# Quantizing the weights of a feed-forward layer: rounding by conversion, low halves from TensorE, two kinds of tiles mixed

**Profiler page.** The page is one execution under the profiler, slowest core; times in us unless marked ns, Lnnn a source line. Parts: engine busy times, 40 slices in busy tenths (PEclk is TensorE's granted clock), DMA queues, the critical chain, the costliest instruction groups (busy, mean ns, idle before and its releaser), DMA issues. The chain is left out here.

```text
span 1391.6 us, 20448 instructions
## 1 busy us (share of the span) xinstructions
PE 1205.7 (87%) x7247; PEld 1043.9 (75%) x7247; DVE 1028.5 (74%) x1934; ACT 638.9 (46%) x1147; POOL 315.8 (23%) x278
## 2 busy tenths in 40 slices
PE   6799995896689981797489999999999999999858
PEld 5688884664468871565379998999989999999746
DVE  4577773998568869893468787887878788887744
ACT  4577772566211102332345555554645555554411
POOL 2566663764000000000402121121111112120012
PEclk9799997996789995999599999999999999999968
DMA  5000001422000002000210111010101111000011
GB/s 197 1 1 0 0 1 33 138 83 74 8 1 0 0 0 82 0 0 5 75 35 27 39 37 42 24 54 14 41 25 39 39 31 46 24 32 1 1 24 61
DMA packets 25782, 46.34 MB, mean 33 GB/s; under 512 B 2928, under 2 KB 9584, under 8 KB 25696
## 3 DMA queue, kind: packets, MB, share of 16 engines
q1 hardware_dynamic: 23104, 36.75, 8.5%
q0 software_dynamic: 2592, 8.46, 2.1%
HBM read 40.29 MB, written 4.92 MB: 32 GB/s over the span
## 5 line engine op out<-in xcount | busy, mean ns | idle before, releaser
L548 POOL TENSOR_TENSOR PTl<-PT,PTh 128x512 fp32r<-128x512 f32 x64 | 82.1, 1284 | 62.7 <-ACT PTh L476 62.7
L1853 DVE TENSOR_TENSOR QT1l<-T,QT1h 128x512 fp32r<-128x512 f32 x64 | 95.0, 1484 | 1.4 <-ACT QT1h L1783 1.4
L1825 ACT ACTIVATE ATh<-ps 128x512 fp32r<-128x512 f32 x64 | 38.3, 598 | 108.7 <-PE ps L1749 108.7
L1806 ACT ACTIVATE E<-ps 128x512 f32<-128x512 f32 x64 | 38.2, 598 | 101.9 <-PE ps L32 101.9
L1777 ACT ACTIVATE SW<-ps 64x512 f32<-64x512 f32 x128 | 75.9, 593 | 13.7 <-DVE T L1837 11.2
L30 PE MATMUL ps<-XTh,Wi0h 128*128 128x256 f32 x256 | 76.1, 297 | 2.5 <-PEq L1479 2.4
L1636 POOL TENSOR_TENSOR Wi1l<-stage,Wi1h 128x768 fp32r<-128x768 f32 x16 | 29.4, 1840 | 206.6 <-ACT Wi1h L1631 206.6
L30 PE MATMUL ps<-XTh,Wi1h 128*128 128x256 f32 x256 | 75.0, 293 | 0.0
L31 PE MATMUL ps<-XTl,Wi0h 128*128 128x256 f32 x256 | 73.4, 287 | 0.0
L32 PE MATMUL ps<-XTh,Wi0l 128*128 128x256 f32 x256 | 73.2, 286 | 0.0
L30 PE MATMUL ps<-V1h,Ph 128*128 128x130 f32 x256 | 68.2, 266 | 5.1 <-DVE Pl L1904 5.1
(11 more groups left out here) (352 smaller groups left out, 4275.8 us busy)
## 6 DMA issues: line engine op xcount, KB each, us to landing
stage<-in_Wqkv SPq DMA_DIRECT2D x32, 384.0 KB, 3.3
stage<-in_Wo SPq DMA_DIRECT2D x32, 256.0 KB, 2.5
wdrows<-w_down_quantized SPq DMA_DIRECT2D x1, 2560.0 KB, 9.8
ctx_in<-in_ctx SPq DMA_DIRECT2D x8, 256.0 KB, 5.1
X<-in_x SPq DMA_DIRECT2D x1, 2048.0 KB, 10.5
w_down_quantized<-H SPq DMA_DIRECT2D x8, 256.0 KB, 2.3
out_x<-X SPq DMA_DIRECT2D x8, 256.0 KB, 2.0
wq_in<-in_L_xattn_Wq SPq DMA_DIRECT2D x1, 1024.0 KB, 12.6
```

The costliest lines, as they stand in the source:

```text
L548: pool.tensor_tensor(by_group(PTs[1], g), by_head(PT[:, g % 2]), by_group(PTs[0], g).bitcast(F32), ALU.subtract).then_inc(pt_lo, 1)
L1825: act.activation(AT[0][:, u], psA.rearrange("p (j n) -> p j n", j=J1), ACT.Copy).then_inc(S["at_hi"], 1)
L1853: dve.tensor_tensor(QT[1][:, at], T[:], QT[0][:, at].bitcast(F32), ALU.subtract)\
```

**Timings so far.**

| what | value |
|---|---|
| time, median of 3 runs | 1393.07 us (1392.87 to 1394.49) |
| the profiled execution | 1393.37 us, span 1391.6 us, mean granted clock 0.926 |
| PE / DVE / ACT / POOL busy over the span | 1205.7 / 1028.5 / 638.9 / 315.8 us |
| window 258 to 278 us (up tiles, gathers of both kinds): PE / DVE / ACT / POOL, clock | 16.70 / 19.55 / 12.73 / 17.27 of 20 us, 1.00 |
| window 278 to 298 us (up tiles): the same | 18.53 / 19.80 / 13.89 / 14.96 of 20 us, 1.00 |
| window 298 to 316 us (the last up tiles): the same | 15.59 / 17.79 / 11.87 / 8.29 of 18 us, 1.00 |
| window 350 to 356 us (the next function begins): the same | 4.26 / 2.84 / 1.19 / 0.00 of 6 us, 0.50 |

**Task.**

```
def _int4_block_qdq(w):                       # blocks of 16 along a row
    wb = w.reshape(out, C // BLK, BLK)
    s = jnp.maximum(jnp.max(jnp.abs(wb), axis=-1, keepdims=True) / 7.0, 1e-08)
    q = jnp.round(jnp.clip(wb / s, -8.0, 7.0)) * s
...
Wg = _quant_w(w_gate, ri_in, SELECT)          # 1376 x 512, columns picked by ri_in
Wu = _quant_w(w_up, ri_in, SELECT)            # 1376 x 512
gate = A @ Wg.T * g
up = A @ Wu.T * g
h = jax.nn.silu(gate) * up
Am, gm = _quant_act(h, ri_mid, SELECT)        # middle features picked by ri_mid
Wd = _quant_w(w_down, ri_mid, SELECT)         # 512 x 1376
y = Am @ Wd.T * gm
```

**Modification.** VectorE's scaling writes 32-bit integers, so that the conversion of its output does the rounding; ScalarE converts back to float in one pass instead of two, and the clip is left out. The low half of an up tile is no longer subtracted by VectorE: TensorE adds minus the high half to the result in PSUM with a matmul by a negated identity matrix, and ScalarE copies what is left. The order of the tiles is five up tiles, then the 12 down tiles with 15 up tiles among them, and at the end two up tiles; the down tiles go column block by column block. The gathers of down tiles begin one step earlier and have one semaphore per column block.

```diff
+        minus = sb("p_minus", [P, P], F32R)
...
-        units = ups + [("down", r, c, n) for r in range(0, D, P) for c, n in IC]
-        UP = len(ups)
...
+        downs = [("down", r, c, n) for c, n in IC for r in range(0, D, P)]
+        FIRST, END = 5, 2
+        units, mixed = list(ups[:FIRST]), len(ups) - FIRST - END
+        for i, unit in enumerate(downs):
+            units.append(unit)
+            units += ups[FIRST + i * mixed // len(downs):FIRST + (i + 1) * mixed // len(downs)]
+        units += ups[-END:]
...
                 def scale(n):
-                    pool.wait_ge(S["clipped"], n + 1)
+                    pool.wait_ge(S["whole"], n + 1)
...
                 for s in range(LAST):
-                    if s + 2 < UP:
-                        gather_rows(s + 2)
-                    if 2 <= s < 2 + len(IT):
-                        gather_down(s - 2)
+                    if s < len(units) and is_up(s) and ups_before(s) + 2 < len(ups):
+                        gather_rows(ups_before(s) + 2)
+                    if 1 <= s < 1 + len(IT):
+                        gather_down(s - 1)
                     if 3 <= s < len(units) + 3:
                         scale(s - 3)
...
                 def turn_out(n):
-                        pe.wait_ge(S["out_hi"], n - 2)
-                        if n - 3 < UP:
-                            pe.wait_ge(S["out_lo"], n - 2)
-                    if n < UP:
+                        if is_up(n - 3):
+                            pe.wait_ge(S["out_lo"], ups_before(n - 3) + 1)
+                        else:
+                            pe.wait_ge(S["out_hi"], n - 2)
+                    if is_up(n):
                         for k in range(KC):
-                            last = pe.transpose(bank_out(n)[:, k, 0:rows], Q[0:rows, n % NQ, k * P:(k + 1) * P],
-                                                ident[0:rows, 0:rows])
+                            last = pe.matmul(bank_out(n)[:, k, 0:rows], Q[0:rows, n % NQ, k * P:(k + 1) * P],
+                                             ident[0:rows, 0:rows], start=k == 0, stop=k == KC - 1, is_transpose=True)
...
+                def subtract_hi(n):
+                    _, m, r, rows = units[n]
+                    pe.wait_ge(S["out_hi"], n + 1)
+                    pe.matmul(bank_out(n)[:, :, 0:rows], minus[:], W[m][0][:, :, r:r + rows], start=False, stop=True,
+                              skip_group_check=True).then_inc(S["rest_psum"], 1)
+
+                for s in range(LAST + 1):
+                    if s < len(units) and is_up(s):
                         turn_in(s)
+                    if s > BACK and is_up(s - BACK - 1):
+                        subtract_hi(s - BACK - 1)
                     if 1 <= s <= len(units):
                         reorder(s - 1)
-                    if s >= BACK:
+                    if BACK <= s < LAST:
                         turn_out(s - BACK)
...
-                def round_(n):
+                def as_float(n):
                     v = V[0:rows_of(n), n % NV, 0:width_of(n)]
                     act.wait_ge(S["scaled"], n + 1)
-                    act.activation(v, v, ACT.Copy, bias=ROUND_INT).then_inc(S["shifted"], 1)
-                    act.wait_ge(S["shifted"], n + 1)
-                    act.activation(v, v, ACT.Copy, bias=-ROUND_INT).then_inc(S["rounded"], 1)
+                    act.activation(v, v.bitcast(I32), ACT.Copy).then_inc(S["whole"], 1)
+
+                def take_rest(n):
+                    _, m, r, rows = units[n]
+                    act.wait_ge(S["rest_psum"], ups_before(n) + 1)
+                    act.activation(W[m][1][:, :, r:r + rows], bank_out(n)[:, :, 0:rows], ACT.Copy).then_inc(S["out_lo"], 1)
...
-                for s in range(LAST):
-                    if s < UP:
+                for s in range(LAST + 1):
+                    if s < len(units) and is_up(s):
                         split_hi(s)
-                    if s >= BACK:
+                    if s > BACK and is_up(s - BACK - 1):
+                        take_rest(s - BACK - 1)
+                    if 2 <= s < len(units) + 2:
+                        as_float(s - 2)
+                    if BACK <= s < LAST:
                         take(s - BACK)
-                    if 2 <= s < len(units) + 2:
-                        round_(s - 2)
...
-                    dve.tensor_tensor(blocks(V[0:rows, n % NV, 0:w]), blocks(bank_w(n)[0:rows, 0:w]), bcast(r, BLK),
-                                      ALU.mult).then_inc(S["scaled"], 1)
...
-                def clip(n):
-                    dve.tensor_scalar(v, v, INT4_MAX, -INT4_MAX - 1, ALU.min, ALU.max).then_inc(S["clipped"], 1)
-
-                def take_lo(n):
-                    dve.tensor_tensor(W[m][1][:, :, r:r + rows], bank_out(n)[:, :, 0:rows],
-                                      W[m][0][:, :, r:r + rows].bitcast(F32), ALU.subtract).then_inc(S["out_lo"], 1)
...
+                    dve.tensor_tensor(blocks(V[0:rows, n % NV, 0:w].bitcast(I32)), blocks(bank_w(n)[0:rows, 0:w]),
+                                      bcast(r, BLK), ALU.mult).then_inc(S["scaled"], 1)
+
+                for s in range(len(units) + 1):
+                    if s < len(units) and is_up(s):
                         split_lo(s)
+                    if s >= 1:
+                        scale_down(s - 1)
```

More of the change, by code:

```diff
@@ L764, in ffn0_prepare_weights @@
         bm, sc, rs = (sb("p_" + n, [P, NV, NB]) for n in ("bm", "sc", "rs"))
-        names = ("idx_loaded ri_loaded pid_ready pick_ready down_gathered in_psum in_hi in_lo w_psum bm_ready "
-                 "sc_ready rs_ready scaled shifted rounded clipped w_ready out_psum out_hi out_lo out_rest as_float eps_added rstd_ready")
+        minus = sb("p_minus", [P, P], F32R)
+        names = ("idx_loaded ri_loaded pid_ready pick_ready minus_ready in_psum in_hi in_lo w_psum bm_ready sc_ready rs_ready "
+                 "scaled whole w_ready out_psum out_hi rest_psum out_lo out_rest as_float eps_added rstd_ready")
         S = {n: sem("p_" + n) for n in names.split()}
         gathered, stored = [sem(f"p_gathered{q}") for q in range(NR)], [sem(f"p_stored{q}") for q in range(NS)]
+        down_gathered = [sem(f"p_down_gathered{c}") for c in range(len(IC))]
         ups = [("up", m, r, rows) for m in range(2) for r, rows in IT]
-        units = ups + [("down", r, c, n) for r in range(0, D, P) for c, n in IC]
-        UP = len(ups)
-        rows_of = lambda n: units[n][3] if n < UP else P
-        width_of = lambda n: D if n < UP else units[n][3]
+        downs = [("down", r, c, n) for c, n in IC for r in range(0, D, P)]
[5 more added lines that the diff above has]
+        units += ups[-END:]
+        is_up = lambda n: units[n][0] == "up"
+        ups_before = lambda n: sum(u[0] == "up" for u in units[:n])
+        downs_before = lambda n: n - ups_before(n)
+        rows_of = lambda n: units[n][3] if is_up(n) else P
+        width_of = lambda n: D if is_up(n) else units[n][3]
         slices = lambda n: [(m - units[n][2], m // P, w) for m, w in IT if units[n][2] <= m < units[n][2] + units[n][3]]
-        bank_in = lambda n: ps[:, n % 2, :].rearrange("p (k n) -> p k n", k=KC)
+        bank_in = lambda n: ps[:, ups_before(n) % 2, :].rearrange("p (k n) -> p k n", k=KC)
         bank_w = lambda n: ps[:, 2 + n % 3, :]
@@ L790, in _ @@
                 count = [0] * NS
-                for n in range(UP, len(units)):
+                for n in range(len(units)):
+                    if is_up(n):
+                        continue
                     _, r, c, width = units[n]
-                    whole = width // P
+                    whole, q = width // P, downs_before(n) % NS
                     sp.wait_ge(S["out_hi"], n + 1)
                     sp.dma_start(w_down[c:c + whole * P, r:r + P].rearrange("(i p) d -> p i d", p=P),
-                                 out[:, n % NS, 0:whole * P].rearrange("p (i d) -> p i d", d=P))\
-                        .then_inc(stored[n % NS], 16)
+                                 out[:, q, 0:whole * P].rearrange("p (i d) -> p i d", d=P)).then_inc(stored[q], 16)
                     rest = width - whole * P
@@ L800, in _ @@
                         sp.dma_start(w_down[c + whole * P:c + width, r:r + P],
-                                     out[0:rest, n % NS, whole * P:(whole + 1) * P]).then_inc(stored[n % NS], 16)
-                    count[n % NS] += 2 if rest else 1
+                                     out[0:rest, q, whole * P:(whole + 1) * P]).then_inc(stored[q], 16)
+                    count[q] += 2 if rest else 1
                 for q in range(NS):
@@ L814, in gather_rows @@
                 def gather_rows(n):
-                    _, m, r, rows = units[n]
+                    _, m, r, rows = ups[n]
                     if n >= NR:
@@ L826, in gather_down @@
                                             bass.IndirectOffsetOnAxis(ap=idx[0:w, m:m + 1], axis=0))\
-                        .then_inc(S["down_gathered"], 16)
```

(98 more changed lines are left out.)

**Predicted.** VectorE was taken to bound the weight stage's up steps, TensorE's queue after the change. Mixing 8 us, drain 2 to 3 us and clock 2 us summed to 13 us less: 1380 us, range 1368 to 1388.

**Outcome.** New time over old: 1.0032, so close to no change.

The changed kernel takes 1398.32 us (median of 7 runs, 1396.13 to 1401.02) against 1394.38 us of the kernel before in the same comparison (1392.31 to 1394.76). The ratio is 1.0032 with a 95% interval of 1.0021 to 1.0044: slower by 0.3%, where 1% faster had been forecast. The profiled execution took 1398.39 us, with a span of 1396.6 us, 5.0 us more than before (1391.6 us).

A forecast was written before the change was run, and what follows sets the result against it.

The forecast's parts named there:

- the mixing: Weight stage: a down tile's transposes behind an up tile run at full clock; pair 4.9 instead of 5.8 us, 8 us gained.
- the drain: End of the weight stage: it ends on up tiles without a store behind it, gaining 2 to 3 us.
- the clock: Start of the next stage: it may begin at a clock above 0.50, gaining 2 us.
- VectorE's share of an up step falls to about 2.7 us: Up steps: VectorE loses the clip (0.60 us) and low half (0.69 us) per tile, leaving about 2.7 us.
- Alone, up steps gain next to nothing, about 3.4 to 3.5 us: Up steps, 3.49 us before: the limit moves from VectorE to TensorE's queue, which waits for ScalarE's copy; 3.4 to 3.5 us.
- The way named to the other side: Each of 22 up steps takes 4.2 us: 16 us lost against 12 gained, 1397 us; chance of slower 0.07.

**Why the prediction was wrong.**

The forecast was 1380 us, 13 us less than before; the kernel got 0.3% slower (1398.32 against 1394.38 us). Two things ate the gain, and neither stood in the sum. They overlap, and in the changed kernel each is worth 10 to 11 us when it is mended alone; the first is called the main one because it also undoes the rounding by itself, without the ring.

**Main cause: the block scale collides with GpSimd.** VectorE's multiply-and-maximum on 32 numbers a row took 0.18 us in the kernel before and 0.70 us in the changed one, 17.4 us over the stage. It ends just after GpSimd's scaling of another tile does (332.62 behind 332.59 us). The clip that went had kept the two apart: GpSimd had waited for it, and so started as the block scale behind it ended (330.77 against 330.78 us). With a reduction in place of that one instruction (0.22 us, also while GpSimd is at work) the changed kernel took 1387.89 instead of 1398.32 us. With the rounding alone changed in the kernel before, the block scale took 0.70 us and the kernel 1393.68 us, no gain at all; with the reduction the same kernel took 1381.61 us. So the new rounding, a clip and a pass of ScalarE less, was worth 11 to 12 us, and the collision took all of it. The Trainium skill, page "SBUF — State Buffer", section "SBUF: two separate sides", has the rule: VectorE and GpSimd share a port pair as an exclusive lock, and between a VectorE instruction in a 2-port mode and a GpSimd instruction, whichever starts first holds it for its whole length. The trace agrees: an instruction of 0.18 us lasted until GpSimd's 1.06 us were over (287.70 behind 287.66 us). That it ran in such a mode is read from its waiting; no row names the mode. The page "VectorE: DVE Perf Modes", section "The perf-mode tier table (the rule you actually need)", gives `tensor_reduce` no such mode; that the reduction was not held up (220 ns beside GpSimd's scaling) agrees too.

**Second cause: the subtracting matmul closes a ring.** It waits for ScalarE's copy, which stands behind a conversion that waits for VectorE, which waits for TensorE's reordering, which stands behind the subtracting matmul of the step. One turn takes 5.99 us for two tiles. Putting the copy ahead of the conversion in the changed kernel gave 1386.92 us, moving the subtracting matmul behind the reordering 1389.89 us, and giving the low halves back to VectorE 1390.24 us. As the block scale lies on the ring, the two causes overlap: the copy ahead of the conversion gives 11.4 us and the reduction 10.4 us alone, together 15.5 us (1382.81 us). The first figure holds part of the other cause, as the block scale fell to 0.43 us there; with the block scale short in both kernels, opening the ring gives 5.1 us (1387.89 to 1382.81 us). Together they make up for the 3.9 us lost and give 11.9 us of gain against before, close to the 13 us of the forecast. That is luck: the forecast had it from the mixing, the drain and the clock, while the runs show it as the gain of the rounding, which without mixing and without the subtracting matmul gave 11.3 us.

Point by point:

- "VectorE's share of an up step falls to about 2.7 us": **wrong**, and the first step that failed. The row of the block scale was taken at its old length, though the clip ahead of it went away. By the prediction's own numbers, 19.80 of 20 us of a step of 3.49 us less 1.29 us, the share would be 2.2 us; the five instructions that stay add up to 2.6 us in the trace of before (0.69, 0.68, 0.18, 0.35 and 0.69 us), so 2.7 us was fair at the old length. The measured 0.70 us of the block scale makes it 3.1 us.
- "Alone, up steps gain next to nothing, about 3.4 to 3.5 us": right in size (3.42 us with the tiles unmixed), and wrong as a verdict on the change. The 3.49 us came from one of the longer steps: the mean of before was 3.22 us. The step was held up by the collision and the ring; with both mended, an up tile takes 2.95 us unmixed.
- "A mixed pair takes 4.9 instead of 5.8 us, so mixing brings 8 us": **wrong**, and the step that decided, as the largest term of the sum. The wait of TensorE was followed back to the copy, but not further to what stands ahead of the copy in ScalarE's program. The pair took 6.0 us, where one up and one down tile of before took 5.5 us (3.22 and 2.27 us), not 5.8. The clock did rise as forecast (granted 0.96 against 0.75 from 300 to 340 us), but the ring set the pace, and unmixing the changed kernel made it 4.4 us faster (1393.93 us). Even with both causes mended the mixing brought nothing: 1380.49 us mixed, 1381.08 us unmixed, with 4.9 and 4.8 us for a pair. So the 4.9 us can be reached, but without the mixing too.
- "The drain is 2 to 3 us shorter": 0.3 us. From the last scaling to the next function it took 8.3 us before (342.21 to 350.53) and 8.0 us after (347.31 to 355.35); the store is gone from it, but two up tiles drain in turn through copy, subtraction and copy.
- "The next function gains 2 us from a higher clock": nothing. It took 25.7 and 25.8 us, and its first 6 us ran at a granted clock of 0.50 as before: in the drain TensorE still waits.
- The way named to the other side, subtraction, copy and rounding chaining up, with 1397 us: right in kind, and too low in its chance. That its number is near the measured 1398.32 us is luck: it was priced for up steps of 4.2 us, which no run shows (3.42 us unmixed); the time was lost in the mixed pairs, and in a collision that it did not name.

**What to carry to other kernels.**

An instruction that is taken away also took time from whoever ran beside it: before a short VectorE instruction is put into a sum at its old length, look at which GpSimd instruction it will now meet, and if it must meet one, look for a form that does not wait (here a reduction in place of a multiply with two constants: 1393.68 to 1381.61 us). When a matmul is made to wait for another engine's result, follow that engine's program order back until the chain ends or comes round to TensorE, and put the matmul behind the work that does not need it. Price each part of a change alone before it is counted as gain: here mixing two kinds of tiles cost 4.4 us with the ring and brought nothing without it, the subtracting matmul brought nothing that a run shows, and the rounding gave all the gain that a run shows.

**What the runs showed of the hardware.**

- The wait for GpSimd is shown as busy time, not as idle time: the block scale of 32 numbers appears with 701 ns, with 1.0 us of idle time in front of all 28. It is seen only by comparing the mean with that of another kernel, or by looking for the GpSimd instruction that ends with it.
- It is the whole rest of the GpSimd instruction that is paid (332.62 behind 332.59, 287.70 behind 287.66 us), so the same VectorE instruction cost 701, 431, 587 and 442 ns in four kernels that differ in order alone or in who makes the low halves.
- VectorE's scaling with an integer output took 691 ns for 128x512, as with a float output (692 ns): the conversion cost nothing there.
